# A state-space block with experts: transposes of a zero tile added to the sums of y on TensorE

**Profiler page.** How to read it: one execution, slowest core, us unless ns; L and a number is a source line. 1 busy time by engine, 2 the same in 40 slices (tenths; PEclk the granted TensorE clock), 3 DMA queues, 4 the chain that set the end, 5 groups by cost and what they waited for, 6 DMA issues and landing times.

```text
span 1294.8 us, 20372 instructions
## 1 busy us (share of the span) xinstructions
PE 1173.3 (91%) x7486; PEld 1008.2 (78%) x7486; DVE 874.7 (68%) x1252; ACT 936.8 (72%) x1599; POOL 865.1 (67%) x561
## 2 busy tenths in 40 slices
PE   8898898899979889997998999898879999999995
PEld 6777797788769778976987897788668777777774
DVE  4697888879888988987898888898861111111125
ACT  4899999999899989989898988998921111111115
POOL 1497877877897798889779978998953221211245
PEclk9998999899989999999999999898989999999998
DMA  3144120121212122111211201133302322333345
GB/s 87 51 125 131 40 76 33 43 88 44 65 43 91 41 67 82 50 51 43 82 39 67 69 33 37 48 115 111 111 25 82 69 54 85 94 102 102 93 123 199
DMA packets 62082, 96.89 MB, mean 75 GB/s; under 512 B 9591, under 2 KB 47628, under 8 KB 61854
## 3 DMA queue, kind: packets, MB, share of 16 engines
q1 hardware_dynamic: 51406, 79.13, 18.7%
q0 software_dynamic: 10032, 15.13, 5.2%
q10 hardware_dynamic: 544, 1.31, 0.3%
HBM read 73.47 MB, written 27.65 MB: 78 GB/s over the span
## 4 chain that ended last, share of the span: by engine, by line
PE 59%; ACT 19%; DVE 8%; POOL 7%; issue 5%; DMA 2%; POOLq 0%; DVEq 0%; ACTq 0%; SPq 0%
PE banks L1423 11%; PE banks L1412 11%; PE banks L1094 10%; PE banks L1105 8%; DVE h L1438 6%; ACT decay L780 6%; ACT uT L797 5%; PE banks L1138 5%; POOL ch L632 3%; PE banks L1208 3%; PE banks L1152 2%; PE banks L1117 2%; PE banks L1162 2%; POOL slot_rows L661 2%; PE banks L1184 2%
## 5 line engine op out<-in xcount | busy, mean ns | idle before, releaser
L632 POOL TENSOR_TENSOR ch<-h,c_bc 128x1024 f32<-128x1024 f32 x255 | 601.8, 2374 | 111.2 <-DVE h L1438 95.6
L1438 DVE TENSOR_TENSOR_SCAN h<-decay,carry,banks 128x512 f32<-128x512 f32 x384 | 474.3, 1265 | 73.0 <-PE banks L1094 47.8
L1094 PE MATMUL banks<-ident,uT 128*128 128x128 f32 x2048 | 330.4, 286 | 75.2 <-DVE h L1438 31.0
L780 ACT ACTIVATE decay<-delta,nega 128x512 f32<-128x512 f32 x512 | 359.6, 713 | 31.2 <-DVE h L1438 28.8
L1094 PEld LDWEIGHTS banks<-ident,uT 128*128 128x128 f32 x2048 | 249.3, 146 | 137.2 <-DVE h L1438 68.0
L1105 PE MATMUL banks<-ident,ch 128*128 128x128 f32 x2048 | 315.3, 281 | 1.7 <-POOL ch L632 1.6
L1105 PEld LDWEIGHTS banks<-ident,ch 128*128 128x128 f32 x2048 | 250.6, 146 | 2.4 <-POOL ch L632 2.4
L1066 ACT ACTIVATE hid<-banks,b_sb 128x640 f32<-128x640 f32 x64 | 50.8, 794 | 221.0 <-PE banks L1412 221.0
L726 POOL DMA_INDIRECT y_rows<-eo_w,gidx x35 | 54.3, 1550 | 202.2 <-DVE eo_w L1730 196.9
L1438 DVE TENSOR_TENSOR_SCAN h<-decay,banks 128x512 f32<-128x512 f32 x128 | 150.7, 1208 | 35.7 <-PE banks L1094 31.1
L797 ACT ACTIVATE uT<-dxT_odd,bcT 128x512 f32<-128x512 f32 x232 | 158.5, 710 | 0.0
(11 more groups left out here) (183 smaller groups left out, 1528.4 us busy)
## 6 DMA issues: line engine op xcount, KB each, us to landing
c_bc<-c_rows SPq DMA_DIRECT2D x64, 512.0 KB, 3.7
w_even<-in_w_dram SPq DMA_DIRECT2D x8, 1024.0 KB, 6.9
w_odd<-in_w_dram SPq DMA_DIRECT2D x8, 1024.0 KB, 7.5
slot_rows<-rows POOLq DMA_DIRECT2D x1, 5160.0 KB, 25.9
xg<-slot_rows SPq DMA_DIRECT2D x7, 645.0 KB, 4.3
x_in<-in_x_dram SPq DMA_DIRECT2D x8, 512.0 KB, 6.4
xb<-in_x_dram SPq DMA_DIRECT2D x8, 512.0 KB, 7.3
y_rows<-rows SPq DMA_DIRECT2D x8, 512.0 KB, 6.4
```

Of the source, the lines that this page charges most:

```text
L632: pool.tensor_tensor(ch[:, j % RC, :, :], h[:, k % RH:k % RH + 2, :], c_bc[:, q % RB, n % 2:n % 2 + 1, :].to_broadcast([P, 2, SEC]), ALU.m ...
L780: act.activation(decay[:, k % RD, :], delta[:, c % 2, g, :], ACT.Exp, scale=nega[:, n % NST, g:g + 1]).then_inc(decay_done, 1)
L1094: mm = pe.transpose(u_ps[k % 2][:, tcol(i)], uT[:, n % 2, i, g * P:(g + 1) * P], ident[:, :])
L1438: dve.tensor_tensor_scan(h[:, k % RH, :], decay[:, k % RD, :], u_ps[k % 2], start, ALU.mult, ALU.add).then_inc(scans, 1)
```

**Old kernel.**

| what | value |
|---|---|
| median of three runs | 1294.79 us (1292.49 to 1294.8) |
| profiled execution | 1296.53 us, span 1294.8 us |
| TensorE busy | 1173.3 us, 91% |
| VectorE busy | 874.7 us, 68% |
| ScalarE busy | 936.8 us, 72% |
| GpSimd busy | 865.1 us, 67% |
| mean granted TensorE clock | 0.962 |

**Reference program.**

```python
xz = einsum('bld,pd->blp', xn, in_proj_w)         # xn: normalized x
xi, z = xz[..., :DI], xz[..., DI:]                # DI = 512
xc = silu(depthwise_conv(xi, 4 taps) + conv_b)
xp = einsum('bli,pi->blp', xc, x_proj_w)          # 1 + 16 + 16 columns
delta = softplus(xp[..., :1] * dt_w + dt_b)
dA = exp(delta[..., None] * A)                    # 16 states a channel
dB = delta[..., None] * Bp[:, :, None, :] * xc[..., None]
h = dA_t * h + dB_t                               # scan over the tokens
y = sum over states of C_t * h, + xc * D_skip
x = x + einsum('bld,di->bli', y * silu(z), out_proj_w)
```

**Modification.** Three steps of each section but the last get a number of matmuls that transpose a tile of zeros and add it to the first 128 columns of y's first bank. They are the last work of their step on TensorE and wait for nothing. The zero tile is a part of `conv_diag` that was unused; VectorE clears it once at the start, and the two waits on `consts_made` count it.

```diff
+FILL = {28: 16, 52: 24, 54: 16}
...
+            def add_zeros(times):
+
+                for _ in range(times):
+                    pe.matmul(y_ps[0][:, 0:P], conv_diag[:, 0, HALO, :], ident[:, :], is_transpose=True, start=False,
+                              stop=False, skip_group_check=True)
...
-            pe.wait_ge(consts_made, 4 + DG * HALO + DG)
+            pe.wait_ge(consts_made, 5 + DG * HALO + DG)
...
+                    add_zeros(FILL.get(k, 0) if c < LAST else 0)
...
+            dve.memset(conv_diag[:, 0, HALO, :], 0.0).then_inc(consts_made, 1)
...
-            dve.wait_ge(consts_made, 4 + DG * HALO + DG)
+            dve.wait_ge(consts_made, 5 + DG * HALO + DG)
```

**Predicted.** Four engines run in step, so added TensorE time is paid unless it falls into a wait. Delays of 9 us less 6 us of clock given back made +3 us: 1298 us, range 1283 to 1311.

**Outcome.** Slower: a run takes 0.59% more time than it did.

The kernel got slower: 1302.72 us (1300.71 to 1304.72, four runs) against 1294.80 us (1292.49 to 1295.72, four runs), a ratio of 1.0059 with a 95% interval of 1.0048 to 1.0071. That is 7.9 us.

The account below looks back on a forecast made before the run.

Parts of the forecast that it names:

- the 16 transposes at step 28: TensorE, each of seven sections: 1.8 us of work ahead of a 1.82 us wait for the scan at step 31, about free.
- the 24 at step 52: TensorE, right behind the 3.71 us wait, not in it, and partly at the low clock: about 3.3 us.
- the delays of steps 52 and 54: TensorE: 5.1 us less waits of 0.87 and 1.66 leaves 2.6; ScalarE hides perhaps half: 1.3 us a section, 9 in all.
- three or four dips of the clock avoided: Shorter TensorE waits keep its clock up; each dip like that at 612 to 624 us loses 1.7 us; gives back 5 to 7.
- the dip behind the wait at step 51: Low TensorE clock, ahead of the additions and where ScalarE sets the pace: counted as nothing.
- the time might end on the other side: Additions at 28 shrink step 51's wait, clock stays up through section ends: 2 us a section, 1284 us; faster overall 0.37.

**Why the prediction was right, and where it missed.**

**The main cause.** The kernel lost 7.9 us because the transposes at steps 52 and 54 of a section together outlast the waits that TensorE has between steps 53 and 58. In the fourth section they hold TensorE for 2.66 us (489.36 to 492.02) and 1.75 us (495.50 to 497.25), 4.41 us in all; the two waits there were 0.87 and 1.66 us, 2.53 us in all. What is over reaches VectorE, whose scan of step 56 comes to wait 1.55 us for its u, the tile that TensorE transposes for it, and through it ScalarE, which sets the pace of that stretch: its decays, the factors of the scans, waited for scans 33.7 us from 95 to 860 us, against 25.2 us before, 8.5 us more. (These waits mark the loss rather than measure it: with the 24 moved as told below they came to 27.8 us and nothing was lost.) The two together, without those at step 28, gave the whole loss (1303.34 against 1294.66 us). Either without the other cost next to nothing: step 54 alone 0.7 us, step 52 alone 1.0 us. And all 56 cost nothing measurable (1294.99 against 1294.66 us) when the 24 stood at the end of step 50, ahead of a wait of some 4 us for uT, the tile of products from which u is transposed, instead of behind it.

The traces show where the time went. From the start of the scan of step 52 to that of step 60, summed over the seven sections, the whole change took 7.6 us more than the kernel before: 2.8 us in the first section, nothing in the second, 1.6 us in the third and 0.6 to 1.1 us in each of the other four. With the transposes at 52 and 54 it was 9.9 us more, with the 24 moved 1.1 us, and in the four runs without one or both of these two places between -1.4 and 1.9 us.

**Point by point.**

- That the 16 transposes at step 28 would be free, hidden in the wait of 1.82 us at step 31: right. Alone they changed the time by -0.2 us, inside the error, and in the trace of the whole change that wait is gone while the u behind it is no later. Not everywhere, though: in the trace with these 16 alone the third and the seventh section, where the clock was low just ahead of step 28, took 1.5 us longer than before from their first scan to that of step 30 and did not regain it; whether the clock or the additions did that is not separated.
- That the 24 at step 52 stand behind the wait of step 51 and cannot use it: right, and it is one of the two parts of the cause; moving them two steps ahead, into that wait, removed the loss.
- That the delays of steps 52 and 54 add up on TensorE, 0.87 + 1.66 us of them being hidden and ScalarE hiding half of the rest, for 1.3 us a section and 9 us in all: right in kind and near in size. The estimate for the additions was 5.1 us and the trace shows 4.41 us in the fourth section, as nearly all of the 24 ran at the full clock there; with step 52 alone they took 3.41 us, close to the 3.3 us assumed. The delay that was left after the waits was put at 2.6 us; VectorE's scan of step 56 was 1.54 us late and that of step 60 0.81 us, so about half was hidden, as assumed: it went into the wait of 2.27 us that VectorE had for ScalarE ahead of the scan of step 60. Over the seven sections it was 7.6 us, unevenly spread, and not 9.
- That three or four dips of the clock avoided would give back 5 to 7 us, 1.7 us for each: wrong, and this is the term that put the forecast at +3 instead of +8 us. The dip from which the 1.7 us were taken, in the window 612 to 624 us, lies at the end of the fifth section and not early in one. It was avoided, and the stretch from the scan of step 60 to the next section's first scan shrank from 5.65 to 4.84 us: 0.8 us given back, half of what was counted. In every trace without that dip, four in all, this stretch took 4.84 us, in the four with it 5.28 to 5.65 us. Added over all seven sections, this stretch gave back 0.8 us in all. The sum had counted the whole of the lost clock as lost time, and three or four such dips.
- That the dip behind the wait at step 51 is worth nothing, as ScalarE sets the pace there: right. With the 24 moved ahead of that wait the stretch from 480 to 492 us was granted 1.00 instead of 0.75 and the mean clock was 0.978 instead of 0.962, but the scan of step 60 still waited 2.27 us for ScalarE, as it had, and the time was that of the kernel before. TensorE was faster where it was not what the others waited for. This run says nothing on the dip at 612 to 624 us, which it still has (0.86).
- That the time might end on the other side if the wait at step 51 shrank and the clock stayed up: the first half did not come (3.71 us before, 4.30 us after in the fourth section), and the run with the 24 moved, in which the clock did stay up behind that wait, was no faster than the kernel before.

The forecast, 1298 us, came within 5 us of the measured 1302.72 us, and its range, 1283 to 1311 us, held a gain as well as a loss, so that the time lies in it proves little. What the runs bear out is the addition of the two delays and ScalarE's share in hiding them; most of the credit for the clock was not there.

That an addition waits for nothing does not make it harmless: the scan that the u of step 56 needs, that of step 54, was the first of the two at 493.24 us and over by 494.6 us, yet this u began at 497.25 us, behind the 16. The Trainium skill says of this, in "TensorE: Matmul & The Clock Gate", section "The mechanism", that matmuls start and end strictly in program order; the trace agrees: no idle time of TensorE stands before that u.

What is not settled: the sections were compared in single traces, so their shares are known only roughly, and why the first section loses most and the second nothing stays open.

**What to carry to other kernels.**

Work put into an engine's idle time has to stand ahead of the wait it is to fill; two steps later the same work is a delay. Slack is spent once: two fillers that are free one at a time are not free together when they draw on the same waits, so try them together and set the sum of their lengths against the sum of the waits up to the next point where another engine waits for this one. And price a low clock by whether that engine is waited for at that time, not by the clock lost in it: here one such stretch cost nothing and another half of what it lost.

**What the runs showed of the hardware.**

Transposes of zeros kept TensorE's clock up. Before, TensorE stood idle for 3.71 us up to 480.80 us, and from 480 to 486 us it was granted 0.50, its low level of 1.2 GHz. With the 24 transposes in that wait 1.52 us of idle time were left, and the clock stayed at 1.00, 2.4 GHz; the kernel was no faster for it (1294.99 against 1294.66 us). The windows before, and in the last fence with the 24 moved (the columns after the length are the busy time of TensorE, its weight loads, VectorE, ScalarE and GpSimd, then the granted clock, the DMA share and GB/s):

```profile
480.00:486.00 6.00, 5.20 (x25) 5.23 (x26) 5.34 (x7) 6.00 (x12) 5.32 (x5) 0.50 0.07 24
```

```profile
480.00:492.00 12.00, 10.25 (x58) 9.26 (x59) 11.34 (x12) 11.52 (x20) 11.23 (x10) 0.75 0.04 13
```

```profile
480.00:492.00 12.00, 9.65 (x73) 8.12 (x72) 11.42 (x11) 11.99 (x21) 10.80 (x10) 1.00 0.06 19
```

A transpose of a 128x128 tile took (492.02 - 489.36) / 24 = 0.11 us in the row, mostly at the full clock, though each is shown with some 0.27 us (the median of the additions), as they overlap.
